# First attention: GpSimd rounds the next row's turns and makes the 16-bit high halves of the late units

**Trace summary.** One profiled execution on the slowest core, in us unless ns is written; L12 is line 12 of the kernel. 1 busy time (PEld: TensorE's weight loads), 2 busy tenths in 40 slices (PEclk: granted clock), 3 DMA queues, 4 the chain that ended last, 5 costly groups with the idle time before them and its releaser, 6 DMA issues. The chain is left out here.

```text
span 2976.2 us, 60140 instructions
## 1 busy us (share of the span) xinstructions
PE 2584.1 (87%) x23772; PEld 1530.3 (51%) x23772; DVE 2199.5 (74%) x5630; ACT 1552.0 (52%) x2508; POOL 884.5 (30%) x631
## 2 busy tenths in 40 slices
PE   1898988988998899898899899997999684899997
PEld 0454544544554545454454455554666572566654
DVE  6788788787877878878878887764765534668775
ACT  4666666765765666666676576542333010334342
POOL 5433333433333334333424324201000214323100
PEclk8999999999999999999999999998998797999998
DMA  3550541234055055043214405406000464211100
GB/s 98 149 136 2 142 124 27 80 119 95 12 160 122 2 142 150 2 131 106 57 51 136 107 2 149 108 2 219 29 29 15 141 194 150 71 43 49 58 8 21
DMA packets 154329, 256.00 MB, mean 86 GB/s; under 512 B 26697, under 2 KB 99138, under 8 KB 145474
## 3 DMA queue, kind: packets, MB, share of 16 engines
q1 hardware_dynamic: 150978, 243.77, 29.6%
q0 software_dynamic: 3072, 8.39, 0.8%
HBM read 156.34 MB, written 95.79 MB: 85 GB/s over the span
## 5 line engine op out<-in xcount | busy, mean ns | idle before, releaser
L947 ACT ACTIVATE eb<-bank,small 128x512 f32<-128x512 f32 x512 | 352.7, 689 | 585.3 <-DVE junk L1000 583.8
L871 PE MATMUL bank<-kT,qbd 128*32 128x512 f16 x6144 | 428.8, 385 | 36.6 <-ACT eb L947 36.6
L1000 DVE TENSOR_SCALAR_CACHE_REDUCE junk<-bank 128x512 f16<-128x512 f32 x512 | 350.8, 685 | 140.1 <-PE bank L871 127.5
L893 PE MATMUL bank<-feat,kron 128*128 128x512 f16 x1536 | 423.2, 385 | 1.2 <-issue 1.2
L1009 DVE SCALAR_TENSOR_TENSOR pb<-bank,eb 128x512 f32<-128x512 f32 x512 | 350.8, 685 | 57.7 <-issue 57.2
L1014 DVE TENSOR_SCALAR pb<-pb,small 128x512 f32<-128x512 f32 x512 | 332.4, 649 | 17.9
L905 PE MATMUL bank<-ident,pb 128*128 128x128 f32 x2048 | 316.6, 278 | 14.8 <-DVE pb L1014 14.5
L905 PEld LDWEIGHTS bank<-ident,pb 128*128 128x128 f32 x2048 | 255.6, 143 | 131.0 <-DVE pb L1014 58.0
L959 ACT ACTIVATE ptT<-bank 128x512 f32<-128x512 f32 x512 | 305.1, 596 | 13.0 <-PE bank L905 12.8
L915 PE MATMUL bank<-ptT,vv 128*64 128x64 f32 x8192 | 273.9, 227 | 11.7 <-ACT ptT L959 11.7
L915 PEld LDWEIGHTS bank<-ptT,vv 128*64 128x64 f32 x8192 | 256.2, 141 | 37.7 <-issue 19.1
(11 more groups left out here) (298 smaller groups left out, 4332.4 us busy)
## 6 DMA issues: line engine op xcount, KB each, us to landing
feat_scratch<-stage SPq DMA_DIRECT2D x64, 1024.0 KB, 6.0
feat<-feat_scratch SPq DMA_DIRECT2D x64, 1024.0 KB, 10.6
stage<-in_boxT SPq DMA_DIRECT2D x32, 256.0 KB, 11.7
w1e<-in_w1T SPq DMA_DIRECT2D x8, 1024.0 KB, 6.4
w2e<-in_w SPq DMA_DIRECT2D x8, 1024.0 KB, 10.2
stage<-in_boxT SPq DMA_DIRECT2D x32, 128.0 KB, 12.6
stage<-in_ctxT SPq DMA_DIRECT2D x8, 512.0 KB, 15.7
xin<-in_x SPq DMA_DIRECT2D x8, 512.0 KB, 11.6
```

Source lines behind the costliest of these rows:

```text
L871: last = pe.matmul(Sb[t % 2][32 * i:32 * i + 32, :], qbd[:, g, x, i, j, :], kT[:, y, 4 * g + i, :], start=(x == y), stop=(x == 1))
L893: last = pe.matmul(G, kron[:, x, HT * g:HT * (g + 1), :].rearrange("p h i -> p (h i)"), feat[:, q % SLOTS, j, y, :], start=False, stop=(x ...
L947: act.activation(eb[:, t % 2, :], Sb[t % 2][:, :], ACT.Exp, bias=small[:, t % 2, 3:4], scale=LOWER).then_inc(s["exp"])
L1000: dve.tensor_scalar(junk[:, t % 2, :], Sb[t % 2][:, :], -LOWER, None, ALU.mult, ALU.min, accum_out=small[:, t % 2, 3:4]).then_inc(s["top"])
```

**Starting point.**

| what | value |
|---|---|
| median of 3 runs | 2976.73 us (2972.78 to 2978.03) |
| the profiled execution: time, span | 2978.06 us, 2976.2 us |
| TensorE, VectorE, ScalarE, GpSimd busy | 87%, 74%, 52%, 30% |
| mean granted TensorE clock | 0.952 |
| VectorE rounding L457, 128x1024 | 64 times, mean 922 ns, median 687 ns, longest 2844 ns |
| VectorE cast L731 of the late units and of units 0 to 3, 128x1024, from `feat` | 64 times, median 692 ns |
| the same cast from `stage` (cosines of the late units) | 32 times, mean 682 ns |
| GpSimd subtract L382 and L743 (from `feat`), 128x1024 | 64 times each, mean 2490 ns and 2275 ns |
| GpSimd cast L371, 128x1024 f32 to f16 | 8 times, mean 1182 ns |
| VectorE normalising L1014, 128x512 | 512 times, mean 649 ns |

**Task.**

```python
def box_relational_embedding(boxes, dim_g=D_G):
    ...
    delta_x = jnp.log(jnp.clip(jnp.abs((cx - jnp.swapaxes(cx, 1, 2)) / w), 0.001, None))
    delta_y = jnp.log(jnp.clip(jnp.abs((cy - jnp.swapaxes(cy, 1, 2)) / h), 0.001, None))
    ...
    mul = (100.0 * pos)[..., None] * dim_mat
    ...
    return jnp.concatenate([jnp.sin(mul), jnp.cos(mul)], axis=-1)
emb = box_relational_embedding(boxes)
g = jax.nn.relu(jnp.einsum('bnmd,hd->bhnm', emb, Wg) + bg[None, :, None, None])
...
a = jnp.einsum('bhqd,bhkd->bhqk', q, k) / jnp.sqrt(jnp.float32(D_K))
mn = jax.nn.softmax(jnp.log(jnp.clip(g, 1e-06, None)) + a, axis=-1)
out = jnp.einsum('bhqk,bhkd->bqhd', mn, v).reshape(b, nq, H * D_V)
```

**Modification.** VectorE no longer rounds the turns: `round_dve` shrinks to `waves_dve`, which rounds only the small block `waves` once a row. GpSimd rounds each turn just before it subtracts. VectorE's casts of the late units (`beside_dve`) are gone; GpSimd casts each half and then subtracts it, and it is GpSimd that waits for the store of the unit before. Units 0 to 3 keep their casts on VectorE. A semaphore `hi_late` is added for the casts on GpSimd.

```diff
--- before.py
+++ after.py
...
@@ -378,6 +378,12 @@
                     pool.wait_ge(s["sep_rnd"], n + 1)
                     pool.tensor_tensor(waves, waves, cin, ALU.subtract).then_inc(s["sep_r"])
                 for f in range(2):
+                    pool.wait_ge(s["t"], 2 * k + f + 1)
+                    if p == 0 and f == 1:
+                        pool.wait_ge(s["sep_r"], n + 1)
+                    if p:
+                        pool.wait_ge(s["r"], 2 * k + f - 1)
+                    pool.tensor_scalar((rounds, cin)[f], turns_pair(p, f), ROUND, -ROUND, ALU.add, ALU.add).then_inc(s["round"])
                     pool.wait_ge(s["round"], 2 * k + f + 1)
                     pool.tensor_tensor(turns_pair(p, f), turns_pair(p, f), (rounds, cin)[f], ALU.subtract).then_inc(s["r"])
 
@@ -443,18 +449,10 @@
                 dve.wait_ge(s["ab"], 8 * n + 2 * p + i + 1)
                 dve.tensor_scalar(logs[:, i, :], logs[:, i, :], qscal[:, at, 0:1], 1e-3, ALU.mult, ALU.max).then_inc(s["clip"])
 
-            def round_dve(n, p, f):
-                k = 4 * n + p
-                if p == 0 and f == 0:
-                    dve.wait_ge(s["clo"], n + 1)
-                    dve.wait_ge(s["sep_arg"], 2 * n + 2)
-                    dve.tensor_scalar(cin, waves, ROUND, -ROUND, ALU.add, ALU.add).then_inc(s["sep_rnd"])
-                dve.wait_ge(s["t"], 2 * k + f + 1)
-                if p == 0 and f == 1:
-                    dve.wait_ge(s["sep_r"], n + 1)
-                if p:
-                    dve.wait_ge(s["r"], 2 * k + f - 1)
-                dve.tensor_scalar((rounds, cin)[f], turns_pair(p, f), ROUND, -ROUND, ALU.add, ALU.add).then_inc(s["round"])
+            def waves_dve(n):
+                dve.wait_ge(s["clo"], n + 1)
+                dve.wait_ge(s["sep_arg"], 2 * n + 2)
+                dve.tensor_scalar(cin, waves, ROUND, -ROUND, ALU.add, ALU.add).then_inc(s["sep_rnd"])
 
             def prepare_dve(n, t):
                 if n == B or t < FIRST or t >= FIRST + 4 * PACE:
@@ -462,8 +460,8 @@
                 p, step = (t - FIRST) // PACE, (t - FIRST) % PACE
                 if step in (1, 2):
                     clip_dve(n, p, step - 1)
-                if step in (5, 6):
-                    round_dve(n, p, step - 5)
+                if p == 0 and step == 5:
+                    waves_dve(n)
 
 
 
@@ -724,14 +722,14 @@
                 if m == 1:
                     dve.wait_ge(s["sep_a"], n + 1)
                 if m >= 2 and 0 in parts:
-                    dve.wait_ge(*stored(m - 2 if m < EARLY else m - 1, n))
+                    dve.wait_ge(*stored(m - 2, n))
                 for i in parts:
                     src, name = ((turns(m), "sin"), (cosine(m), "cos"))[i]
                     dve.wait_ge(s[name], 8 * n + m + 1)
                     dve.tensor_copy(stage[:, home(m), 2 * i:2 * i + 2, 0, :], src).then_inc(s["hi"])
 
             def low_dve(n, m):
-                dve.wait_ge(s["hi"], 16 * n + 2 * m + 2)
+                dve.wait_ge(s["hi"], 8 * n + 2 * m + 2)
                 dve.tensor_tensor(stage[:, home(m), 2:4, 1, :], cosine(m), stage[:, home(m), 2:4, 0, :],
                                   ALU.subtract).then_inc(s["lo_odd"])
 
@@ -739,19 +737,23 @@
                 for i, src in enumerate((turns(m), cosine(m))):
                     if i == 1 and m in (1, 3):
                         break
-                    pool.wait_ge(s["hi"], 16 * n + 2 * m + i + 1)
+                    pool.wait_ge(s["hi"], 8 * n + 2 * m + i + 1)
                     pool.tensor_tensor(stage[:, home(m), 2 * i:2 * i + 2, 1, :], src, stage[:, home(m), 2 * i:2 * i + 2, 0, :],
                                        ALU.subtract).then_inc(s["lo"])
 
-            def beside_dve(n, t):
-                m, step = EARLY + (t - UNIT_AT - 2) // UNIT_STEP, (t - UNIT_AT - 2) % UNIT_STEP
-                if t >= UNIT_AT + 2 and m < 8 and step < 2:
-                    high_dve(n, m, (step,))
+
 
             def beside_pool(n, t):
                 m, step = EARLY + (t - UNIT_AT - 2) // UNIT_STEP, (t - UNIT_AT - 2) % UNIT_STEP
                 if t >= UNIT_AT + 2 and m < 8 and step == 0:
-                    low_pool(n, m)
+                    pool.wait_ge(*stored(m - 1, n))
+                    for i, (src, name) in enumerate(((turns(m), "sin"), (cosine(m), "cos"))):
+                        k = 8 * n + 2 * (m - EARLY) + i + 1
+                        pool.wait_ge(s[name], 8 * n + m + 1)
+                        pool.tensor_copy(stage[:, home(m), 2 * i:2 * i + 2, 0, :], src).then_inc(s["hi_late"])
+                        pool.wait_ge(s["hi_late"], k)
+                        pool.tensor_tensor(stage[:, home(m), 2 * i:2 * i + 2, 1, :], src, stage[:, home(m), 2 * i:2 * i + 2, 0, :],
+                                           ALU.subtract).then_inc(s["lo"])
 
             def between_dve(n):
                 if n == 0:
@@ -1039,7 +1041,6 @@
                             separable_dve(b + 1)
                             key_dve(b + 1, 2)
                     if t < TILES:
-                        beside_dve(b, t)
                         tokens_dve(b + 1, t)
                         prepare_dve(b + 1, t)
 
@@ -1071,12 +1072,11 @@
                 scales_dve()
                 for i in range(2):
                     clip_dve(0, 0, i)
+                waves_dve(0)
                 for p in range(4):
-                    round_dve(0, p, 0)
                     if p < 3:
                         for i in range(2):
                             clip_dve(0, p + 1, i)
-                    round_dve(0, p, 1)
                     if p == 0:
                         for t in range(NTILE * 2):
                             tokens_dve(0, t)
```

More of the change, by code:

```diff
@@ L210, in build @@
                         "ln_stat ln_aggr ln_root ln xT xhi xlo k_mm k_hi k_lo q_mm q_hi q_lo v_mm v_out wo_mm res x1_out "
-                        "box_in ctx_in xin_in xres_in xbo chi clo rb size ab clip log t round r sep_log sep_arg sep_rnd "
+                        "box_in ctx_in xin_in xres_in xbo chi clo rb size ab clip log t round r sep_log sep_arg sep_rnd hi_late "
                         "sep_r sep_sin sep_step sep_b sep_a sep_in0 sep_in sepA fold sin cos hi lo lo_odd f0 f1 f2 f3 f4 f5 f6 f7 st_even st_odd sep_out", "x_")
```

**Predicted.** The prediction took TensorE to bound the rows, waiting where VectorE has side work. Gains of 31 and 42 us less losses of 5 and 8 us gave 60 us, taken as 50: 2927 us, between 2892 and 2964 us.

**Effect.** Change in run time: -0.45%.

The changed kernel takes 2963.03 us (median of 5 runs, 2958.52 to 2964.34) against 2976.73 us (5 runs, 2969.82 to 2978.74). The ratio is 0.9955, with a 95% interval of 0.994 to 0.9971. The profiled execution has a span of 2962.0 us against 2976.2 us.

What follows compares the result with a forecast made beforehand.

Steps and rivals of the forecast that it cites:

- the price of a meeting between the two engines: While GpSimd works at the late units, VectorE's normalising takes 1.26 instead of 0.49 us, a 128x4 multiply 2.13 us.
- longer normalising: Outside the late units, VectorE's normalising takes longer beside GpSimd, a loss of 8 us.
- Where the time was lost before: TensorE's 82.3 us behind VectorE's multiply come, in the row read, at the first pair and four late units.
- The first pair: First pair of turns: 0.6 + 2.5 + 1.4 us of clock, 4.5 us in each of 7 rows, 31 us gained.
- The first three late units: Late units before the last: only about 1.7 us of their gaps go in each of 8 rows.
- The last late unit: Last of the four late units: about 3.5 us of gaps and clock go in each of 8 rows.
- Pairs 1 to 3: Pairs of turns behind the first: TensorE doesn't wait for the rounding there, so nothing is gained.
- The strongest way to the other side: Late units and pairs: VectorE waits for whole GpSimd instructions, 2 us more each, about 2995 us; slower had 9%.
- The start: At the start GpSimd rounds and subtracts in turn instead of behind VectorE, a loss of some 5 us.

**Why the sign was right and the size four times too large.**

**The main cause of the outcome.** The change takes away the waits that it was meant to take away, and GpSimd's longer lists then hold VectorE at new moments and give TensorE new gaps. Gained were 32.5 us from the start of the first pair of turns up to tile 43, and 23.3 us at the late units. Lost were 17.1 us right behind the first pair (tiles 43 to 48), 19.6 us at pairs 1 and 2 (tiles 48 to 63) and 8.2 us at the start. At pairs 1 and 2 GpSimd now reaches its two-input subtract at a moment of its own, 0.1 to 0.2 us before VectorE's normalising, which then waits for the whole of it (2.48 instead of 0.49 us), and TensorE behind it (1.27 us). That is shown: with GpSimd rounding only the first pair of each next row, and everything else of the change kept, the kernel took 2932.8 us against 2963.0 us. With GpSimd's rounding in the other pairs replaced by a shorter pass, so that the same subtracts fell elsewhere, it took 2948.0 us. With the subtract there replaced by a one-input pass that is even longer (2.78 against 2.35 us) but holds VectorE for less, it took 2949.7 us. (These last two kernels leave out part of the computation.) The loss behind the first pair is read from the trace alone.

**The step that failed** is the price of a meeting between the two engines. The forecast took it from the kernel before, where a normalising beside GpSimd took 1.26 us, and set 8 us for all longer normalising outside the late units, with no gap of TensorE at the pairs behind the first. In the changed kernel VectorE's instruction starts with the subtract and takes 2.5 us, at the clip behind the first pair (seven times) and at the normalising of pairs 1 and 2 (14 times), and 1.9 to 2.3 us at the first late unit. Of the 49 us by which the forecast sum was too high, some 15.5 are missing at the first pair, 14 at the first three late units, 11.6 at pairs 1 to 3 and the normalising, 4 at the last late unit and 3 at the start.

**Where the time was lost before** was read rightly. The forecast said that TensorE's 82.3 us behind VectorE's multiply lie at the first pair and the late units; these waits fell to 42.3 us. The clock fall behind the 2.56 us gap of the first pair is gone in all rows. The one behind the last late unit is gone in three of seven rows and stays, shorter or as long, in the four others (61.4 us at 1.2 GHz in all before, 13.7 us after).

**The first pair, forecast at 31 us, gave 15.5.** The gap of 2.56 us and the clock fall went as said, and up to tile 43 the rows gained 32.5 us. But GpSimd's chain there grew to 2.35 + 3.81 + 2.53 + 3.80 + 2.40 us, and its last subtract met the clip of pair 1, which took 2.57 us and gave TensorE a new gap of 1.77 us at tile 44. The step counted what leaves VectorE and not where the longer chain ends.

**The first three late units, forecast at 1.7 us a row, gave nothing.** With the late casts moved alone (2953.5 us), tiles 7 to 11 lose 1.0 us in each row and tiles 11 to 19 win 0.8 us back. The forecast took a normalising beside GpSimd at 1.26 us; at unit 4 two took 2.29 and 1.93 us. That 1.26 us was the length at the moment at which the kernel before had put the subtract, not the price of meeting one.

**The last late unit, forecast at 3.5 us a row, gave 3.0** (24.0 us in 8 rows), from the clock, in part, and from one of the two 2.1 us waits of the small root steps: one stayed (a 128x4 step at 661.99 took 2.09 us).

**Pairs 1 to 3, forecast to cost nothing but a share of 8 us of longer normalising, cost 19.6 us.** The forecast had no row for GpSimd's rounding and never priced it: it takes 3.77 us, 1.6 times the subtract. It gave VectorE 2.1 us to spare in four tiles; but the transposes of the same tile stand behind each normalising, and one wait of 2.0 us shows there at once. The strongest way to the other side named this mechanism (a normalising that waits for a whole GpSimd instruction), with 2 us a late unit and pair; measured were 1.4 us at two pairs of a row (19.6 us over 14 pairs) and nothing at the third. Its time of 2995 us doesn't follow from its price: 2 us at 32 late units and 28 pairs are 120 us, which on the forecast of 2927 us make 3047 us.

**The start, forecast at 5 us, cost 8.2**, and 10 us against the kernels that keep VectorE's rounding there (first bias matmul at 119.2 against 109.1 and 109.3 us). GpSimd's list in the first row, of the kernel before and of the changed one, shows why:

```profile
30.11 2.52 POOL L382 TENSOR_TENSOR feat<-feat,stage 128x1024 f32<-128x1024 f32 x1
33.60 2.35 POOL L382 TENSOR_TENSOR feat<-feat,stage 128x1024 f32<-128x1024 f32 x1 [0.96 <-DVE stage L457]
```

```profile
30.66 3.81 POOL L386 TENSOR_SCALAR stage<-feat 128x1024 f32<-128x1024 f32 x1
34.56 2.35 POOL L388 TENSOR_TENSOR feat<-feat,stage 128x1024 f32<-128x1024 f32 x1
36.87 4.15 POOL L386 TENSOR_SCALAR stage<-feat 128x1024 f32<-128x1024 f32 x1
```

A rounding that VectorE does in 0.69 us and GpSimd in 3.8 us stands here on a chain that nothing else covers in full.

**The sum.** Forecast were 31 + 42 - 5 - 8 = 60 us, taken as 50; the trace has 15.5 + 23.3 - 8.2 - 19.6 = 11 us, with some 1 us in the stretches between and 2.3 us behind the last tile; the two profiled executions are 14.2 us apart. What stays open: whether the 3.8 us rounding could be made cheap on GpSimd in another form wasn't tried.

On the waits, the Trainium skill's page "SBUF — State Buffer", section "Who interferes with whom", says that VectorE in a two-port mode and GpSimd contend for a shared port pair, which the first to start holds for its whole instruction. For GpSimd's two-input passes the traces agree: every normalising that started inside an L388 ended 0.27 to 0.29 us after its end. For its one-input float32 roundings they don't: a normalising that started 1.15 to 1.77 us into one took its usual 0.49 us.

**What to carry to other kernels.**

Moving elementwise work from VectorE to GpSimd frees VectorE by the length of the pass, and at once can make VectorE's SBUF-to-SBUF work wait where the two meet (the multiply that reads PSUM took 685 ns before and after); price a meeting by the longest wait behind a GpSimd instruction (here 2.0 us), not by the one that the old order happened to show (0.8 us). Where the critical engine has less to spare than that, only the pass that itself stands in front of a gap is worth moving; here one pair in four and the casts, for 43 us, against 14 us for all. Look for a row of the very operation on the engine that is to do it: 128x1024 takes 1.04 us as a cast on GpSimd, 2.4 us as a subtract and 3.8 us as a two-operation rounding.

**What the runs showed of the hardware beyond what was expected.**

GpSimd's one-input float32 pass doesn't hold VectorE from end to end. During the 3.63 to 3.82 us roundings, a normalising that started 1.15 to 1.77 us after the rounding's start took 0.48 to 0.49 us, as when GpSimd is idle; those that started at 2.94 took 1.14 us and ended 0.28 us after the rounding; seven that started at 3.7, just before its end, took 0.49 us; and the seven clips that started at 0.23 took 1.25 us instead of 0.48. Four clips of the first row, 2.0 to 2.8 us into a rounding, took 0.48 us each. The offsets repeat from row to row. So the hold seems to lie in about the first and the last microsecond of the pass. Why it does isn't shown.

A multiply by a constant on GpSimd, 128x1024 in float32, took 2.78 us, longer than the two-input subtract of the same size (2.36 us), and the rounding, two operations in one pass, took 3.8 us.
